# One-hots of the source's low part: compared in 16 bit, eight tiles innermost, and read by TensorE with a stride

**Profile.** How to read it: one execution, slowest core, us unless ns; L and a number is a source line. 1 busy time by engine, 2 the same in 40 slices (tenths; PEclk the granted TensorE clock), 3 DMA queues, 4 the chain that set the end, 5 groups by cost and what they waited for, 6 DMA issues and landing times. The chain is left out here.

```text
span 1110.3 us, 14935 instructions
## 1 busy us (share of the span) xinstructions
PE 926.0 (83%) x5666; PEld 583.7 (53%) x5666; DVE 464.6 (42%) x1198; ACT 228.4 (21%) x453; POOL 205.6 (19%) x226
## 2 busy tenths in 40 slices
PE   1778889999999988998888988987847885799990
PEld 0335455566567864576544545555333454477770
DVE  7548720232221122312167767765554335322231
ACT  1346621122100001300212232221301121111110
POOL 2100000000100002000177777771010000211103
PEclk9998999999999996998569999999557796799995
DMA  6100000000100121002133333331037840111102
GB/s 181 43 1 1 1 1 1 1 11 29 39 1 1 36 71 46 1 1 67 43 105 104 107 104 103 105 105 26 0 98 198 222 129 23 39 35 34 29 20 80
DMA packets 37742, 62.24 MB, mean 56 GB/s; under 512 B 6634, under 2 KB 26654, under 8 KB 37510
## 3 DMA queue, kind: packets, MB, share of 16 engines
q1 hardware_dynamic: 28307, 36.63, 11.6%
q0 software_dynamic: 8976, 24.52, 7.8%
q10 hardware_dynamic: 384, 0.07, 0.0%
HBM read 57.06 MB, written 4.15 MB: 55 GB/s over the span
## 5 line engine op out<-in xcount | busy, mean ns | idle before, releaser
L1420 POOL DMA_INDIRECT ee_got<-table,src_idx x160 | 153.8, 962 | 48.7 <-issue 48.0
L937 DVE COPY rl_sums<-rl_sum 128x375 f32<-128x375 f32 (+1 forms) x64 | 31.0, 484 | 197.5 <-PE rl_sum L826 197.3
L862 PE MATMUL rl_acc<-wide_weights,rl_sums 128*125 128x256 f32 x320 | 82.1, 387 | 0.8 <-issue 0.8
L1212 PE MATMUL la_bank<-edge_units,m 128*128 128x512 f32 (+1 forms) x108 | 63.4, 670 | 12.6 <-ACT edge_units L1218 7.4
L826 PE MATMUL rl_sum<-counts,xs 125*128 125x375 bf16 (+1 forms) x480 | 71.5, 301 | 2.7 <-PEq L2396 2.7
L826 PE MATMUL rl_sum<-counts,rl_hs 125*128 125x375 bf16 (+1 forms) x480 | 70.0, 297 | 1.4 <-DVE rl_hs L918 1.1
L557 PE MATMUL ce_ps<-ce_keys,ce_low 128*125 128x480 bf16 x158 | 48.5, 406 | 25.4 <-DVE ce_keys L529 14.3
L862 PEld LDWEIGHTS rl_acc<-wide_weights,rl_sums 128*125 128x125 f32 x320 | 55.7, 187 | 19.0 <-DVE rl_sums L937 10.7
L826 PEld LDWEIGHTS rl_sum<-counts,xs 125*128 125x128 bf16 x480 | 46.1, 99 | 29.2 <-issue 12.3
L1514 PE MATMUL ee_tp<-m,edge_units 64*128 64x256 f32 x320 | 51.0, 430 | 12.0 <-ACT edge_units L1218 6.2
L576 ACT CAST counts<-ce_ps 125x480 f32 x79 | 50.0, 633 | 53.1 <-PE ce_ps L559 44.3
(11 more groups left out here) (426 smaller groups left out, 1374.7 us busy)
## 6 DMA issues: line engine op xcount, KB each, us to landing
experts_w<-e_dram SPq DMA_DIRECT2D x16, 682.0 KB
experts_w<-e_dram SPq DMA_DIRECT2D x8, 570.0 KB
ee_got<-table,src_idx POOLq DMA_INDIRECT x160
expert_results<-mx_y SPq DMA_DIRECT2D x17, 128.0 KB, 1.7
wide_weights<-W_dram SPq DMA_DIRECT2D x2, 1024.0 KB, 17.7
wide_weights<-W_dram SPq DMA_DIRECT2D x8, 256.0 KB, 2.6
wide_weights<-f_dram SPq DMA_DIRECT2D x8, 256.0 KB, 2.8
f<-f_dram SPq DMA_DIRECT2D x1, 2048.0 KB, 7.8
```

What stands on the lines that cost most here:

```text
L862: last = nc.tensor.matmul(out_of(t), sums[:, k % 3, (t - lo) * P:(t - lo) * P + P], B["W"][:, c, r, :], start=(layer == 1 and at == 0 and ...
L1212: nc.tensor.matmul(bank[:], K.buf["m123"][0:rows_in, layer, :], self.r[0:rows_in, cols], start=True, stop=True).then_inc(self.made, 1)
L1420: nc.gpsimd.indirect_dma_start(got[:, n % BUFS, j, :], None, table, bass.IndirectOffsetOnAxis(ap=B["src_idx"][:, T:T + 1], axis=0)).then_i ...
```

**Timings so far.**

| what | value |
|---|---|
| median of three runs | 1108.39 us |
| the profiled execution's own time | 1112.0 us |
| its span in the trace | 1110.3 us |
| TensorE matmul busy | 926.0 us (83%) |
| VectorE busy | 464.6 us (42%) |
| ScalarE busy | 228.4 us (21%) |
| GpSimd busy | 205.6 us (19%) |
| first low compare starts | 23.4 us |
| last low compare starts | 137.6 us |
| last matmul of the count build starts | 142.2 us |

**Task.**

```python
xW = jnp.einsum('ni,rio->rno', x, W)          # 8 relations
msg = xW[edge_type, src]
agg = jax.ops.segment_sum(msg, dst, num_segments=num_nodes)
return agg + x @ self_w + b
```

**Patch.** The low one-hots of eight tiles keep their place but change their order: 125 values outside, the eight tiles innermost. Both operands of the compare become 16 bit: a count that repeats each value eight times, which GpSimd writes once, and a 16-bit copy of `src_lo`, which VectorE makes once, ahead of the first compare. TensorE reads one tile's 125 one-hots as weights from every eighth element, a step of 16 bytes.

```diff
-    low = K.tmp("ce_low", [128, LOW_BUFS, TILES, P], BF16)
+    low = K.tmp("ce_low", [128, LOW_BUFS, P, TILES], BF16)
+    count8 = K.tmp("ce_count8", [128, P, TILES], BF16)
+    src16 = K.tmp("ce_src16", [128, ET], BF16)
+    numbered, narrowed = K.new("ce_numbered"), K.new("ce_narrowed")
...
     def _(pool):
+        pool.iota(count8[:], pattern=[[1, P], [0, TILES]], base=0, channel_multiplier=0, allow_small_or_imprecise_dtypes=True).then_inc(numbered, 1)
         pool.wait_ge(normalised.sem, normalised.base + NT)
...
         dve.wait_ge(S["key_numbers"], 1)
+        dve.wait_ge(numbered, 1)
+        nc.vector.tensor_copy(src16[:], B["src_lo"][:]).then_inc(narrowed, 1)
+        dve.wait_ge(narrowed, 1)
         for i in range(PAIRS):
...
-                nc.vector.tensor_tensor(low[:, b % LOW_BUFS, :, :], B["iota"][:, 0:P].unsqueeze(1).to_broadcast([128, TILES, P]),
-                                        B["src_lo"][:, TILES * b:TILES * b + TILES].unsqueeze(2).to_broadcast([128, TILES, P]), ALU.is_equal).then_inc(low_hot, 1)
+                nc.vector.tensor_tensor(low[:, b % LOW_BUFS, :, :], count8[:],
+                                        src16[:, TILES * b:TILES * b + TILES].unsqueeze(1).to_broadcast([128, P, TILES]), ALU.is_equal).then_inc(low_hot, 1)
...
         def lows(T):
-            return low[:, T // TILES % LOW_BUFS, T % TILES, :]
+            return low[:, T // TILES % LOW_BUFS, :, T % TILES]
```

**Predicted.** It took the count build, about 119 of 1110 us, as bound by mutual waits with no engine full. 3 us won against 0.3 to 4 us given back meant no measurable change: 1107.5 us, range 1101 to 1117.

**After the run.** The edit cost 1.0% of the run time.

The change makes the kernel slower by 1%: 1118.26 us median of four runs (1115.31 to 1126.97) against 1107.36 us of the kernel before (four runs, 1102.49 to 1112.02), ratio 1.0104 with a 95% interval of 1.0058 to 1.0149. Ratios in this document leave out slow runs, over 1.5% above the fastest of the same kernel: two of five of the experiment with all but the stride and three of ten of the one with half the stride, the traced run of each among them, and none of any other kernel.

A forecast was written before the change was run, and what follows sets the result against it.

The forecast's parts named there:

- the price of the strided load: TensorE's count build: if the stride doubled loads, 79 exposed ones with 0.05 us more each give back some 4 us at most.
- strongest way to the other side: TensorE's count build: loads outlast matmuls hiding them, 0.15 us for 79 pairs, 12 us, less 3, about 1117 us.
- the price of the new compare: VectorE's low compare in the count build: from 1.194 us to 0.69 us, if it runs at the 16-bit key compares' rate.
- the 10 forecast: VectorE in the count build sheds 20 x 0.5 = 10 us of compare time, at best what could be won.
- 2 us for shorter waits for low one-hots: TensorE's direct wait for low one-hots is 4.2 us; halving the compare takes at most about half of it, 2 us.
- 1 us for keys: TensorE's 14.3 us of waits for key one-hots: 1 us won, since something else makes single waits of up to 3.3 us.
- the half that the forecast allowed: Halving the low compare takes at most about half of TensorE's 4.2 us direct wait for low one-hots.
- no engine is full: Count build, about 119 of the 1110 us: TensorE, ScalarE and VectorE wait for each other, none fully busy.
- 0.3 us for the narrowing copy: VectorE gains one narrowing copy, some 0.3 us, set against the gain.

**Why the prediction was wrong.**

The forecast was no measurable change, 1107.5 us within 1101 to 1117; the kernel took 1118.26 us, against 1107.36 us before.

**The main cause is the stride of the weight loads.** TensorE reads a tile's 125 low one-hots 16 bytes apart, and a load that took 0.136 us takes 0.325. With the stride alone, and the old 32-bit compare, the kernel was slower by a ratio of 1.0115 (1.0055 to 1.0175), as much as with the whole change (1.0104). With everything but the stride (TensorE read 125 adjacent elements of the same buffer, so that it counted other edges), the loads were at 0.136 us again and the count build had the pace of before: six pairs of edge tiles took 7.16 us, against 7.75 us with the stride. The starts of two successive products of the attention's values, which lie six pairs apart in TensorE's timeline, show it. Before:

```profile
118.20 0.73 PE L635 MATMUL ei_ps<-ta_w,v 125*32 125x313 f32 x8
...
125.36 0.73 PE L635 MATMUL ei_ps<-ta_w,v 125*32 125x313 f32 x8
```

After:

```profile
124.34 0.73 PE L642 MATMUL ei_ps<-ta_w,v 125*32 125x313 f32 x8
...
132.09 0.73 PE L642 MATMUL ei_ps<-ta_w,v 125*32 125x313 f32 x8
```

All but the stride:

```profile
119.69 0.73 PE L643 MATMUL ei_ps<-ta_w,v 125*32 125x313 f32 x8
...
126.85 0.73 PE L643 MATMUL ei_ps<-ta_w,v 125*32 125x313 f32 x8
```

- **The step that failed: the price of the strided load.** The forecast reckoned with a doubling, and with only the first load of a pair exposed: 0.05 us for each of 79 pairs, 4 us at most. The load grew 2.4 times, and it is not the first alone that shows: with a new load every 0.23 us, the three loads of a pair set its pace, and a pair that waits for nothing grew by 0.23 us (0.46 to 0.69). Of this, about 0.1 us per pair reaches the end at full clock: (7.75 - 7.16) / 6 = 0.10 in the later part, (8.72 - 8.27) / 4 = 0.11 in the earlier, where a block is four pairs and a projection of the attention. The rest goes into waits that shrink, above all TensorE's for ScalarE's copies, 10.6 to 3.6 us. Of the 8.4 us by which the count build ends later, this term is about 5.4: 4.0 us in the later part, and the 1.4 us that the earlier part lost apart from the clock (next point). To these come 3.9 us from the clock and 0.55 us ahead of the first block, less 1.4 us won. The forecast had named the true course as its strongest way to the other side, loads that outlast the matmuls that hide them, at 0.15 us a pair and 1117 us; that mechanism was right and its weight too small. That its 1117 us come so near to the measured time is partly luck: a pair lost 0.1 us and not 0.15, and the clock, which it did not have, made up for it. A load's recorded 0.136 us was also read as if it could only be hidden or exposed; what counts is how fast a new load can follow, and no row of before has a strided one to read that from.

- **A term that was missing: the clock.** From 54 to 70 us the granted clock fell to 0.68 on average with the 16-byte stride, in three traces of three, and stayed at 1.00 in three of three with adjacent loads. The earlier part has four such blocks; the two that lie there took 10.64 and 10.65 us, where the first and fourth take 8.72 at full clock: (10.64 + 10.65) - 2 x 8.72 = 3.9 us, near half of the 8.4 us by which the count build ends later. (Up to 0.4 us of it may be the blocks' own: before, the second and third took 8.50 and 8.40 us at full clock, the first 8.27.) Why it fell stays open. From 30 to 54 us, ahead of the fall, the matmuls were busier, 19.97 of 24 us against 18.14 before; but with the stride alone, where the clock fell, and with all but the stride, where it did not, they were equally busy, 18.91 us. The busy time of the weight loads does part the two: 12.2 to 12.7 us with the 16-byte stride, 8.9 to 9.1 without. What the traces show is that the fall in this place comes with the stride. Later in the count build every trace has some time at the lower clock, and with all but the stride it had 17.1 us of it in all, as many as after the change.

- **Right: the price of the new compare.** Worked out as 0.69 us from two key compares with as many elements, it took 0.673; VectorE shed 9.2 us of the 10 forecast.

- **Right in kind, too large in size: what that is worth.** The forecast gave 2 us for shorter waits for low one-hots and 1 us for keys. The waits did shrink (4.2 to 1.3 us and 14.3 to 10.6; with all but the stride the first went to 0.7, more than the half that the forecast allowed), yet time was won only between about 74 and 96 us. There VectorE comes near to full (before, 9.45 of the 10 us from 80 to 90 us), which the forecast's "no engine is full" had missed: 22.10 to 20.66 us there, 1.4 us, and 1.24 us without the stride. In the later part, which held 1.9 of the 4.2 us, six pairs took 7.16 us with either compare. With all but the stride the wait for low one-hots was gone there, and VectorE waited 16.0 us for TensorE's pairs in place of 9.8 (102 to 156 us): the engines wait for each other in a ring, and what VectorE saved it waited.

- **The start cost nothing that lasted, where the forecast set 0.3 us for the narrowing copy.** The copy took 0.24 us, and the first compare ran beside GpSimd's cast and took 1.66 us, so that the first count matmul came at 29.64 in place of 28.67 us. The second pair's came at 32.58 against 32.67 us: the lost time was gone before it could be passed on. The 0.55 us by which the first block begins later (41.06 against 40.51 us) come behind that, 0.38 of them in the first matmuls of the first projection, 2.62 against 2.24 us; in second traces of the same two kernels these took 2.57 and 2.36 us, and 3.09 us with all but the stride, so this varies by itself.

**What to carry to other kernels.**

A layout that suits one engine's compare is paid by the engine that reads it: before making elements of a weight tile non-adjacent, measure one load at the new step, and compare it with the matmul that has to hide it (here 0.325 us, and a new load every 0.23 us, behind a 480-column matmul that makes way after some 0.2 us, where 0.136 us had hidden). Work taken from an engine that waits in a ring with two others was worth something here only in the stretch where that engine was nearly full, 1.4 of 10 us. Where the compare needs several tiles innermost, fewer of them may give it the same speed: with four the compare was as fast as with eight here, and six pairs lost 0.12 us in place of 0.59. Whether the kernel with four is as fast as before is not settled: its ratio was 1.0012 (0.9963 to 1.0061), but its ten runs spread from 1098.83 to 1117.53 us.

**What the runs showed of the hardware that was not expected.**

The duration of a weight load of 125 16-bit columns depends on the step between them: 0.136 us at 2 bytes, 0.19 to 0.21 at 8, 0.325 at 16. The Trainium skill, "Advanced Engine Details and Errata", section "SBUF Cachelines", says that consecutive accesses are at full performance within a 16-byte line, that a line needs at least two hits, and that a different line on each access is penalised. The large rise from 8 to 16 bytes agrees with it; the 0.06 to 0.08 us that a load already paid at 8 bytes, with two hits to a line, is more than these rules lead one to expect.

The granted clock of TensorE fell in a stretch in which it had been at its upper level before, with the same matmuls and only longer loads: 0.68 over 54 to 70 us in three traces with the 16-byte step, 0.92 with half of it, 1.00 in three traces with adjacent loads.

VectorE's compare of two tensors and GpSimd's cast disturb each other, with 32-bit operands and with 16-bit ones. The first compare before and GpSimd's cast beside it (timeline):

```profile
23.38 1.19 DVE L517 TENSOR_TENSOR ce_low<-iota,src_lo 128x1000 bf16<-128x1000 f32 x1
...
23.53 2.15 POOL L494 CAST xs<-h 125x1280 bf16<-125x1280 f32 x1 [20.75 <-DVE h L306]
```

and after:

```profile
23.78 1.25 POOL L498 CAST xs<-h 125x1280 bf16<-125x1280 f32 x1 [19.15 <-DVE h L306]
23.90 1.66 DVE L524 TENSOR_TENSOR ce_low<-ce_count,ce_src 128x1000 bf16<-128x1000 bf16 x1
```

Before, the compare took its usual 1.19 us and the cast 2.15, where a later cast of the same shape took 1.25; after, the cast took 1.25 and the compare 1.66, where the later ones took 0.67. In both, the one that started first took its usual time and the other paid. The Trainium skill, "GPSIMD Engine Reference", section "Specifications", names this contention for VectorE's instructions with two operands in SBUF; the 1.66 us and the 2.15 us agree with it.
